# A four-layer graph network on one core: fp32 lookups in the ranking stage, and 75 of 100 chunks of products moved to the GIN stage

## The chip, the cores and the metric

The kernel runs on one core of a Trainium2 chip. The metric is the time of one execution on the device, in microseconds, and lower is better. It is given as the median of several runs. The profile comes from one further execution.

## What is computed

The reference runs four graph layers on 50000 nodes with 256 features and 12500 edges, each followed by a residual sum and a layer norm. Only the start of the first layer matters here:

```python
msgs = edge_vals[:, None] * x[edge_col]
agg = jax.ops.segment_sum(msgs, edge_row, num_segments=n)
h = (1.0 + eps[0]) * x + agg
h = _bn_relu(h @ W1 + b1, g1, be1)
...
```

The batch norm needs the mean and variance of `h @ W1` over all nodes. The kernel gets them from the Gram matrix of h, with a column of ones beside it, before any product with W1 is made. Write c for the scaled input (1 + eps) x. Then h = c + agg, and the Gram matrix of h is the sum of the products of c with itself (the input's own products) and of terms that differ from zero only at nodes with an edge.

## The kernel before, in words

Every engine has its own program, and stages follow one another with a barrier between them. Inside a stage, `run_stages` (lines 892 to 907) writes out each engine's order by hand: at turn t of the loop, a step with lag l works on tile t - l. The steps of one turn stand in the order of the list. The loop is unrolled by four (RING), with some turns ahead of it and behind it written out.

The **ranking stage** (`rank`, lines 374 to 586) finds the place of each edge in the order by source and in the order by destination. It has 100 tiles of 125 edges. For each tile:

- DVE makes one-hot rows of the high and the low byte of both keys (line 473), and compares keys inside the tile (line 485).
- PE turns the one-hot rows (lines 532 and 533), looks the counts so far up (`find`, line 544) and adds this tile to the counts in PSUM (`count_in`, line 553).
- ACT copies the table of counts out of PSUM (`copy_table`, line 436), copies the turned one-hot rows (`copy_hot`, line 449), and rounds the table to bf16 (`round_table`, line 442). DVE subtracts what was rounded from the table, which gives a second bf16 part (`table_rest`, line 510). A lookup therefore takes two bf16 products for each of the two keys and each of two halves: eight matmuls.
- DVE picks the looked-up count (line 494) and makes the places (line 503). POOL scatters the edge's record to its place in both orders (line 178, two indirect DMAs for each tile).

Beside each tile, the same stage handles one chunk of 500 rows of x. SP loads it (line 415, 448 KB and 52 KB), ACT scales it (`scale`, line 456), SP stores it to H (line 421), and PE adds its own products to the Gram matrix (`moments`, line 564). These are eight fp32 matmuls, four row groups by two column halves; the second half leaves out the columns that symmetry gives, and line 459 and line 570 fill them in at the end. There are two slots for chunks. A load into a slot waits until the slot was scaled (line 413). A scaling waits for its load, for the slot's store two chunks ago and for the products of the chunk before (lines 453 to 455).

A short stage (`segments`, line 590) follows. Then comes the **GIN stage** (`gin_edges`, lines 656 to 778), again with 100 tiles of 125 edges, now in the order by source, and one more step for the leading segment. For each tile POOL scatters the finished rows of the tile three back (line 178) and gathers the rows of x at both ends (line 174, `xd` and `xs`). ACT scales both (lines 699 and 705). DVE sums along segments and makes the rows to store (lines 727, 736, 743, 751 and 757). PE adds the terms of the edges to the Gram matrix (line 774, two fp32 matmuls with 257 columns). SP issues nothing in this stage. POOL may gather tile t once ACT has used the buffers of tile t - 4, and it may scatter a tile once DVE has made its row.

The stage `moments` (line 788) turns the Gram matrix into scales and shifts, and the layer's matrix products follow.

## Time and profile before

| what | value |
|---|---|
| median of 3 runs | 4693.48 us (4684.24 to 4694.18) |
| profiled execution | 4682.8 us |
| span of its trace | 4681.1 us |
| ranking stage, first own scaling to the next stage's first instruction | 141.78 to 592.64 us |
| GIN stage, first gather to last scatter | 618.51 to 1089.82 us |
| PE busy over the span | 3446.2 us (74%) |
| DVE, ACT, POOL busy | 72%, 57%, 63% |

The span is the time between the first and the last instruction of the trace. The two stages that change take about a fifth of it. Shares over the whole span say little about them, so the prediction reads each stage by itself. In the rows, "PEclk" is the clock that was granted to TensorE as a share of 2.4 GHz, and "DMA share" is the mean busy share of the 16 DMA engines. An fp32 matmul leaves two records, each with a weight load before it.

### The profile page before, as it was taken

The numbers are of one execution on the slowest core, as the hardware profiler recorded it, in microseconds if no ns is written. First come the engines' busy times: TensorE is split into PE (matmuls) and PEld (weight loads), VectorE is DVE, ScalarE is ACT, GpSimd is POOL, SyncE is SP. The second block draws the span as 40 slices with busy tenths as digits, with TensorE's granted clock in tenths as the row PEclk, the third lists the DMA queues.
The fourth block names the chain that finished last, engine by engine and source line by source line (L and its number), as shares of the span: only waits on it lengthen the run. The fifth ranks groups of instructions, "written<-read, shape, count | busy, mean of one in ns | idle before, by whom it ended". The sixth has DMA issues, their size and how long they took to land. (4 is left out here: it accounts for less than half of the span.)

```text
span 4681.1 us, 93016 instructions
## 1 busy us (share of the span) xinstructions
PE 3446.2 (74%) x17524; PEld 2582.1 (55%) x17524; DVE 3387.5 (72%) x12137; ACT 2690.7 (57%) x6436; POOL 2931.9 (63%) x2825
## 2 busy tenths in 40 slices
PE   4999924447999997777777767777779857760488
PEld 2799912225888884555555545555568734430365
DVE  7788833334556558999999989989955576650698
ACT  0688712223666667888888858878844335540376
POOL 0466668884433436777777768888777636667576
PEclk9999955557999998999999978778789979995799
DMA  1788823333444448888888843333345446653344
GB/s 42 194 235 237 222 65 80 79 80 100 163 158 166 158 153 247 261 261 261 261 262 262 262 141 96 98 99 99 97 118 128 108 118 188 187 162 83 93 135 118
DMA packets 450182, 734.79 MB, mean 157 GB/s; under 512 B 171320, under 2 KB 284846, under 8 KB 450029
## 3 DMA queue, kind: packets, MB, share of 16 engines
q1 hardware_dynamic: 276204, 571.18, 40.4%
q0 software_dynamic: 173824, 162.17, 14.5%
q14 instruction: 131, 1.07, 0.1%
q8 instruction: 23, 0.38, 0.0%
HBM read 351.68 MB, written 389.16 MB: 158 GB/s over the span
## 5 line engine op out<-in xcount | busy, mean ns | idle before, releaser
L1208 PE MATMUL nodes_xp<-w_self,nodes_x3T 128*125 128x256 f32 x1600 | 448.5, 403 | 232.0 <-DVE nodes_elu L1314 231.9
L1080 POOL TENSOR_TENSOR mlp_r_parts<-mlp_r,mlp_r_parts 128x500 fp32r<-128x500 f32 x200 | 253.6, 1268 | 406.2 <-ACT mlp_r_parts L1066 397.3
L1344 POOL TENSOR_SCALAR nodes_x<-nodes_u,nodes_r,nodes_nm 125x256 f32<-125x256 f32 x800 | 447.8, 573 | 79.2 <-DVE nodes_nm L1307 79.2
L1208 PEld LDWEIGHTS nodes_xp<-w_self,nodes_x3T 128*125 128x125 f32 x1600 | 268.4, 187 | 312.4 <-issue 196.3
L774 PE MATMUL gram<-gin_both,gin_am 125*128 125x257 f32 x404 | 205.2, 663 | 267.7 <-DVE gin_both L757 267.7
L1352 POOL TENSOR_TENSOR nodes_v<-nodes_elu,nodes_x 125x512 f32<-125x512 f32 x200 | 253.6, 1268 | 222.8 <-DVE nodes_elu L1314 221.6
L1105 DVE BATCH_NORM_STATS2 mlp_stats<-mlp_y 128x500 f32 (+1 forms) x200 | 136.2, 681 | 254.9 <-ACT mlp_y L1056 254.9
L774 PEld LDWEIGHTS gram<-gin_both,gin_am 125*128 125x128 f32 x404 | 117.8, 321 | 355.0 <-issue 336.5
L178 POOL DMA_INDIRECT by_src<-rank_recs,rank_place x100 | 119.7, 1197 | 288.1 <-DVE rank_recs L504 287.5
L1019 PE MATMUL mlp_y<-mlp_hT,mlp_w 128*128 128x500 f32 x1200 | 298.8, 398 | 1.3 <-DVE mlp_hT L1096 0.8
L1019 PE MATMUL mlp_y<-mlp_r_parts,mlp_w 128*128 128x500 f32 x1200 | 287.4, 388 | 0.8 <-ACT mlp_y L1056 0.8
L564 PE MATMUL gram<-rank_xc 125*128 125x257 f32 (+1 forms) x1600 | 279.1, 328 | 0.0
L564 PEld LDWEIGHTS gram<-rank_xc 125*128 125x128 f32 x1600 | 249.2, 191 | 22.4
L1064 ACT ACTIVATE mlp_r<-mlp_y,affine 128x500 f32<-128x500 f32 x200 | 153.9, 769 | 182.2 <-PE mlp_y L1019 182.2
L727 DVE SCALAR_TENSOR_TENSOR gin_acc<-gin_acc,same,gin_msg 125x256 f32<-125x256 f32 x100 | 48.4, 484 | 286.9 <-ACT gin_msg L699 207.8
L1019 PEld LDWEIGHTS mlp_y<-mlp_r_parts,mlp_w 128*128 128x128 f32 x1200 | 225.2, 188 | 47.3 <-POOL mlp_r_parts L1080 1.1
L1221 ACT ACTIVATE nodes_z<-nodes_y,affine 128x250 f32<-128x250 f32 x400 | 216.3, 588 | 51.8 <-ACT nodes_r L784 39.1
L1019 PEld LDWEIGHTS mlp_y<-mlp_hT,mlp_w 128*128 128x128 f32 x1200 | 219.7, 190 | 41.2 <-DVE mlp_hT L1096 1.0
L178 POOL DMA_INDIRECT out<-att_fin,write x101 | 123.8, 1226 | 187.9 <-DMA att_fin<-G 182.7
L699 ACT ACTIVATE gin_msg<-gin_xd,srec 125x256 f32<-125x256 f32 x100 | 50.7, 507 | 310.4 <-DMA gin_xd<-x,other 310.4
L1240 ACT ACTIVATE nodes_x<-nodes_u,nodes_nm,nodes_r 125x256 f32<-125x256 f32 x400 | 219.1, 601 | 0.0
L1328 DVE TENSOR_SCALAR nodes_out<-nodes_v,nodes_mv,nodes_r 125x256 f32<-125x256 f32 x400 | 209.7, 564 | 6.7 <-ACTq L1261 6.7
(406 smaller groups left out, 11689.4 us busy)
## 6 DMA issues: line engine op xcount, KB each, us to landing
X<-nodes_x SPq DMA_DIRECT2D x200, 448.0 KB
Y<-mlp_y SPq DMA_DIRECT2D x100, 500.0 KB
nodes_y<-Y SPq DMA_DIRECT2D x100, 500.0 KB
rank_xin<-x SPq DMA_DIRECT2D x100, 448.0 KB
XP<-rank_xc SPq DMA_DIRECT2D x100, 448.0 KB
mlp_h<-XP SPq DMA_DIRECT2D x100, 448.0 KB
nodes_x<-x SPq DMA_DIRECT2D x100, 448.0 KB
out<-nodes_out SPq DMA_DIRECT2D x100, 448.0 KB
```

What stands on the lines that cost most here:

```text
L178: self.pool.indirect_dma_start(table, bass.IndirectOffsetOnAxis(index, 0), rows, None, bounds_check=self.bound, oob_is_err=False).then_inc ...
L564: mm = pe.matmul(gram[:, m, 128 * m:F + 1], xc[:, s, j, 128 * m:128 * m + 128], xc[:, s, j, 128 * m:F + 1], start=False, stop=True, skip_g ...
L774: mm = pe.matmul(gram[:, m, 0:F + 1], am[:, s, 128 * m:128 * m + 128], both[:, s, 0:F + 1], start=False, stop=True, skip_group_check=True)
L1019: mm = pe.matmul(out[:, m, 0:CH], w[:, a, k, 128 * m:128 * m + 128], rows[:, s, b, k, :], start=((k, a, b) == terms[0]), stop=((k, a, b) = ...
L1064: act.activation(r[:, s, m, :], y1[:, m, 0:CH], ACT.Relu, bias=aff[:, 1, m:m + 1], scale=aff[:, 0, m:m + 1]).then_inc(s_r, 1)
L1080: pool.tensor_tensor(rp[:, s, 1, m, :], r[:, s, m, :], rp[:, s, 0, m, :], ALU.subtract).then_inc(s_rp, 1)
L1208: pe.matmul(xp[:, b, j, :], x3T[:, s, k, P * j:P * j + P], w_self[:, k, 0:F], start=(k == 0), stop=False)
L1221: act.activation(z[:, s, m, :], y[:, c, m, HC * h:HC * h + HC], ACT.Relu, bias=aff[:, 3, m:m + 1], scale=aff[:, 2, m:m + 1]).then_inc(s_z, 1)
L1240: act.activation(x3[:, at.slot(LONG), j, :], u[:, s, j, :], ACT.Identity, bias=nm[:, s, 2, j:j + 1], scale=r[:, s, 2, j:j + 1]).then_inc(s ...
L1328: dve.tensor_scalar(out[:, s, j, :], v[:, s, j, :], mv2[:, s, j, 0:1], r2[:, s, j:j + 1], ALU.subtract, ALU.mult).then_inc(s_out, 1)
L1344: pool.tensor_scalar(dst[:, s, j, :], u[:, s, j, :], r[:, s, k, j:j + 1], nm[:, s, k, j:j + 1], ALU.mult, ALU.add).then_inc(done, 1)
L1352: pool.tensor_tensor(v[:, s, :, :], el[:, s, :, :], x3[:, at.slot(LONG), :, :], ALU.add).then_inc(s_v, 1)
```

## The change

The rounding step, the subtraction and the table of bf16 parts go. The table's copy gets four slots, the turned one-hot rows are kept in fp32, and a lookup is four fp32 matmuls. Loads, scalings and stores of all 100 chunks stay in the ranking stage. There, PE makes the own products of the first 25 chunks only; the scalings after those wait for all 25. A new helper, `run_two_parts`, writes a stage out with one list of steps up to a tile and another from there. In the GIN stage, the first three of every four tiles take one chunk each. SP loads it again from x, ACT scales it into a buffer of its own, and PE adds its products with all 257 columns for both halves. There is one buffer for the load and one for the scaled chunk.

```diff
--- before.py
+++ after.py
@@ -38,6 +38,7 @@
 CH = 4 * P
 NCH = N // CH
 KH = F // 128
+LATE = 75
 EPS = 1e-5
 ALPHA = 0.2
 H1, C1 = 4, 64
@@ -380,16 +381,15 @@
     ph = Phase(nc, "rank")
     hot = ph.sb("hot", [P, RING, 2, 2, 256], BF16)
     keyb = ph.sb("keyb", [P, RING, 2, 128])
-    hotT = ph.sb("hotT", [128, RING, 2, 2, P], BF16)
-    table = ph.sb("table", [128, 2, 2, 2, 256])
-    table_bf = ph.sb("table_bf", [128, RING, 2, 2, 2, 256], BF16)
+    hotT = ph.sb("hotT", [128, RING, 2, 2, P])
+    table = ph.sb("table", [128, RING, 2, 2, 256])
     junk = ph.sb("junk", [P, 4, 256])
     parts = ph.sb("parts", [P, RING, 2, 2])
     place = ph.sb("place", [P, RING, 2], I32)
     recs = ph.sb("recs", [P, RING, RC])
     keyf = env["keyf"]
     upper = ph.sb("upper", [128, 128])
-    s_upper, s_lower, s_high, s_low = ph.sem("upper"), ph.sem("lower"), ph.sem("table_rounded"), ph.sem("table_rest")
+    s_upper, s_lower = ph.sem("upper"), ph.sem("lower")
     xin = ph.sb("xin", [P, 2, 4, F])
     xc = ph.sb("xc", [P, 2, 4, F + 4])
     tab = ph.ps("tab", [128, 2, 512])
@@ -430,17 +430,10 @@
             act.wait_ge(s_one, 2)
 
             def copy_table(at):
-                b = at.slot(2)
+                s = at.slot(RING)
                 wait(act, s_count, at.count(1))
-                wait(act, s_low, at.count(1, -1))
-                act.copy(table[:, b, :, :, :].rearrange("p k h n -> p k (h n)"), tab[:, :, :]).then_inc(s_tab, 1)
-
-            def round_table(at):
-                s, b = at.slot(RING), at.slot(2)
-                act.wait_ge(s_tab, at.count(1, 1))
                 wait(act, s_look, at.count(1, 1 - RING))
-                act.copy(table_bf[:, s, 0, :, :, :].rearrange("p k h n -> p (k h n)"),
-                         table[:, b, :, :, :].rearrange("p k h n -> p (k h n)")).then_inc(s_high, 1)
+                act.copy(table[:, s, :, :, :].rearrange("p k h n -> p k (h n)"), tab[:, :, :]).then_inc(s_tab, 1)
 
             def copy_hot(at):
                 s = at.slot(RING)
@@ -454,8 +447,16 @@
                 wait(act, s_h[s], at.uses(2, 32))
                 wait(act, s_gr, at.count(1, -1))
                 act.activation(xc[:, s, :, 0:F], xin[:, s, :, :], ACT.Copy, scale=env["onep"][0:P, :]).then_inc(s_xc, 1)
-            run_stages(act, [(1, copy_table), (1, copy_hot), (1, round_table), (0, scale)], T)
-            act.wait_ge(s_gr, T)
+
+            def scale_only(at):
+                s = at.slot(2)
+                act.wait_ge(s_x[s], at.uses(2, 32, 32))
+                wait(act, s_h[s], at.uses(2, 32))
+                act.wait_ge(s_gr, NCH - LATE)
+                act.activation(xc[:, s, :, 0:F], xin[:, s, :, :], ACT.Copy, scale=env["onep"][0:P, :]).then_inc(s_xc, 1)
+            run_two_parts(act, [(1, copy_table, copy_table), (1, copy_hot, copy_hot), (0, scale, scale_only)],
+                          T, NCH - LATE)
+            act.wait_ge(s_gr, NCH - LATE)
             act.copy(upper[:, :], gram[:, 0, 128:F]).then_inc(s_upper, 1)
 
         @block.vector
@@ -503,14 +504,7 @@
                 dve.tensor_tensor(place[:, s, :], parts[:, s, :, 0], parts[:, s, :, 1], ALU.add).then_inc(s_place, 1)
                 dve.tensor_copy(recs[:, s, :], env["rec"][:, at.col, :].rearrange("p o r -> p (o r)")).then_inc(s_place, 1)
 
-            def table_rest(at):
-                s, b = at.slot(RING), at.slot(2)
-                dve.wait_ge(s_high, at.count(1, 1))
-                wait(dve, s_look, at.count(1, 1 - RING))
-                dve.tensor_tensor(table_bf[:, s, 1, :, :, :].rearrange("p k h n -> p (k h n)"),
-                                  table[:, b, :, :, :].rearrange("p k h n -> p (k h n)"),
-                                  table_bf[:, s, 0, :, :, :].rearrange("p k h n -> p (k h n)"), ALU.subtract).then_inc(s_low, 1)
-            run_stages(dve, [(4, find), (0, one_hot), (4, places), (1, same_before), (2, table_rest)], T)
+            run_stages(dve, [(4, find), (0, one_hot), (4, places), (1, same_before)], T)
 
         @block.tensor
         def _(pe):
@@ -536,13 +530,12 @@
             def find(at):
                 s, b = at.slot(RING), at.slot(2)
                 pe.wait_ge(s_hotT, at.count(1, 1))
-                pe.wait_ge(s_low, at.count(1, 1))
+                pe.wait_ge(s_tab, at.count(1, 1))
                 wait(pe, s_found, at.count(2, -2))
                 for key in range(2):
                     for half in range(2):
-                        for part in range(2):
-                            mm = pe.matmul(look[:, b, key, :], hotT[:, s, key, half, :], table_bf[:, s, part, key, half, :],
-                                           start=(half + part == 0), stop=(half + part == 2))
+                        mm = pe.matmul(look[:, b, key, :], hotT[:, s, key, half, :], table[:, s, key, half, :],
+                                       start=(half == 0), stop=(half == 1))
                 mm.then_inc(s_look, 1)
 
             def count_in(at):
@@ -564,7 +557,7 @@
                         mm = pe.matmul(gram[:, m, 128 * m:F + 1], xc[:, s, j, 128 * m:128 * m + 128], xc[:, s, j, 128 * m:F + 1],
                                        start=False, stop=True, skip_group_check=True)
                 mm.then_inc(s_gr, 1)
-            run_stages(pe, [(1, turn), (3, find), (1, count_in), (1, moments)], T)
+            run_two_parts(pe, [(1, turn, turn), (3, find, find), (1, count_in, count_in), (1, moments, None)], T, NCH - LATE)
 
             pe.wait_ge(s_upper, 1)
             pe.matmul(gram[:, 1, 0:128], upper[:, :], env["ident"][:, :], start=False, stop=True, skip_group_check=True).then_inc(s_lower, 1)
@@ -661,13 +654,36 @@
     msg, hs = ph.sb("msg", [P, RING, F]), ph.sb("hs", [P, RING, F])
     acc, lead = ph.sb("acc", [P, RING, F]), ph.sb("lead", [P, F])
     am, both, hrow = ph.sb("am", [P, RING, F]), ph.sb("both", [P, RING, F + 4]), ph.sb("hrow", [P, RING, F])
+    xin, xc = ph.sb("xin", [P, 4, F]), ph.sb("xc", [P, 4, F + 4])
+    s_xl, s_xc, s_xg = ph.sem("x_loaded"), ph.sem("x_scaled"), ph.sem("x_gram")
+    x_v = d["x"].rearrange("(c p j) f -> c p j f", p=P, j=4)
     cps = ph.ps("carried", [P, 512])
     s_d, s_s, s_sc = ([ph.sem(f"{n}{k}") for k in range(RING)] for n in ("dst_rows", "src_rows", "stored"))
     (s_msg, s_hs, s_acc, s_lead, s_am, s_row, s_both, s_gr, s_init, s_c) = (
         ph.sem(n) for n in ("message", "scaled", "summed", "lead_summed", "emitted", "rows_ready", "both", "gram",
                             "init", "carried"))
 
+    PER = LATE * RING // T
+
+    def chunk_of(at):
+        return at.uses(RING, PER, NCH - LATE + at.slot(RING))
+
+    def done_before(at, per=1, plus=0):
+        return at.uses(RING, PER * per, at.slot(RING) * per + plus)
+
+    def three_of_four(step):
+        return lambda at: step(at) if at.slot(RING) < PER and not at.is_lead else None
+
     with nc.Block() as block:
+        @block.sync
+        def _(sp):
+            @three_of_four
+            def load_chunk(at):
+                wait(sp, s_xc, done_before(at))
+                for a, n in CUTS:
+                    sp.dma_start(xin[a:a + n, :, :], x_v[bass.ds(chunk_of(at), 1), a:a + n, :, :].rearrange("o p j f -> (o p) j f")).then_inc(s_xl, 16)
+            run_stages(sp, [(0, load_chunk)], T)
+
         @block.gpsimd
         def _(pool):
             dram = Rows(ph, pool, N)
@@ -703,14 +719,21 @@
                 act.wait_ge(s_s[s], at.uses(RING, 16, 16))
                 wait(act, s_both, at.count(1, 1 - RING))
                 act.activation(hs[:, s, :], xs[:, s, :], ACT.Copy, scale=env["onep"][0:P, :]).then_inc(s_hs, 1)
-            run_stages(act, [(1, message), (1, scaled)], T + 1)
+
+            @three_of_four
+            def scale_chunk(at):
+                act.wait_ge(s_xl, done_before(at, 32, 32))
+                wait(act, s_xg, done_before(at))
+                act.activation(xc[:, :, 0:F], xin[:, :, :], ACT.Copy, scale=env["onep"][0:P, :]).then_inc(s_xc, 1)
+            run_stages(act, [(1, message), (1, scaled), (3, scale_chunk)], T + 1)
 
         @block.vector
         def _(dve):
             dve.memset(acc[:, RING - 1, :], 0.0).then_inc(s_init, 1)
             dve.memset(lead[:, :], 0.0).then_inc(s_init, 1)
             dve.memset(both[:, :, F:F + 4], 1.0).then_inc(s_init, 1)
-            dve.wait_ge(s_init, 3)
+            dve.memset(xc[:, :, F:F + 4], 1.0).then_inc(s_init, 1)
+            dve.wait_ge(s_init, 4)
 
             def add(at):
                 s = at.slot(RING)
@@ -774,7 +797,17 @@
                     mm = pe.matmul(gram[:, m, 0:F + 1], am[:, s, 128 * m:128 * m + 128], both[:, s, 0:F + 1],
                                    start=False, stop=True, skip_group_check=True)
                 mm.then_inc(s_gr, 1)
-            run_stages(pe, [(2, carry_over), (4, moments)], T + 1)
+
+            @three_of_four
+            def chunk_moments(at):
+                pe.wait_ge(s_xc, done_before(at, 1, 1))
+                for j in range(4):
+                    for m in range(KH):
+                        mm = pe.matmul(gram[:, m, 0:F + 1], xc[:, j, 128 * m:128 * m + 128], xc[:, j, 0:F + 1],
+                                       start=False, stop=True, skip_group_check=True)
+                mm.then_inc(s_xg, 1)
+            pe.wait_ge(s_init, 4)
+            run_stages(pe, [(2, carry_over), (4, moments), (4, chunk_moments)], T + 1)
     ph.end()
 
 
@@ -905,6 +938,34 @@
         for lag, step in steps:
             if 0 <= t - lag < total:
                 step(At(0, unroll, t - lag))
+
+
+def run_two_parts(eng, steps, total, split, unroll=RING, behind=4):
+
+    most = max(lag for lag, _, _ in steps)
+
+    def alone(t):
+        for lag, early, late in steps:
+            step = early if t - lag < split else late
+            if 0 <= t - lag < total and step is not None:
+                step(At(0, unroll, t - lag))
+    head = unroll * -(-(most + behind) // unroll)
+    middle, rest = unroll * (split // unroll), unroll * -(-(split + most) // unroll)
+    for t in range(head):
+        alone(t)
+    with eng.Fori(head // unroll, middle // unroll) as turn:
+        for a in range(unroll):
+            for lag, early, _ in steps:
+                early(At(turn, unroll, a - lag))
+    for t in range(middle, rest):
+        alone(t)
+    with eng.Fori(rest // unroll, total // unroll) as turn:
+        for a in range(unroll):
+            for lag, _, late in steps:
+                if late is not None:
+                    late(At(turn, unroll, a - lag))
+    for t in range(unroll * (total // unroll), total + most):
+        alone(t)
 
 
 def run_unrolled(eng, steps, total, ring=RING):
```

## Rows read from the trace of the kernel before

**Rows 1.** Busy time of each engine in two stretches (columns PE, PEld, DVE, ACT, POOL, PEclk, DMA, GB/s)

```profile
450.00:582.00 132.00, 132.00 (x1023) 123.50 (x1022) 111.47 (x500) 104.37 (x119) 81.45 (x61) 1.00 0.85 229
618.00:1087.00 469.00, 203.05 (x396) 116.16 (x397) 182.00 (x502) 101.54 (x200) 377.38 (x300) 0.50 0.32 79
```

**Rows 2.** Timeline of PE, one ranking tile (start us, us, engine, line, out<-in)

```profile
176.88 0.27 PE L532 MATMUL rank_hT<-ident_bf,rank_hot 125*128 125x125 bf16 x2
...
177.32 1.04 PE L544 MATMUL rank_look<-rank_table_bf,rank_hotT 128*125 128x256 bf16 x8
178.20 0.60 PE L553 MATMUL rank_tab<-rank_hot 125*128 125x256 bf16 x4
178.64 2.79 PE L564 MATMUL gram<-rank_xc 125*128 125x257 f32 x16
181.27 0.27 PE L532 MATMUL rank_hT<-ident_bf,rank_hot 125*128 125x125 bf16 x2
```

**Rows 3.** Timeline of ACT: the scalings of tiles 2, 19, 25 and 99

```profile
149.75 1.15 ACT L456 ACTIVATE rank_xc<-rank_xin,onep 125x1024 f32<-125x1024 f32 x1 [0.62 <-DMA rank_xin<-x]
...
223.37 1.15 ACT L456 ACTIVATE rank_xc<-rank_xin,onep 125x1024 f32<-125x1024 f32 x1 [0.43 <-DMA rank_xin<-x]
...
249.33 1.15 ACT L456 ACTIVATE rank_xc<-rank_xin,onep 125x1024 f32<-125x1024 f32 x1
...
574.79 1.15 ACT L456 ACTIVATE rank_xc<-rank_xin,onep 125x1024 f32<-125x1024 f32 x1 [0.46 <-DMA rank_xin<-x]
```

**Rows 4.** Waits of ACT, 150 to 225 us (us in total, times, longest)

```profile
ACT rank_xc L456 <- DMA rank_xin<-x: 12.2, 18, 1.1
```

**Rows 5.** Busy time of each engine, 150 to 225 us

```profile
150.00:225.00 75.00, 75.00 (x581) 70.00 (x581) 63.63 (x289) 61.55 (x70) 43.17 (x32) 1.00 0.89 240
```

**Rows 6.** Groups of the ranking stage by shape (busy us, mean ns of one, idle before)

```profile
L510 DVE TENSOR_TENSOR rank_table_bf<-rank_table,rank_table_bf 128x1024 bf16<-128x1024 f32 x100 | 121.9, 1219 | 0.0
...
L456 ACT ACTIVATE rank_xc<-rank_xin,onep 125x1024 f32<-125x1024 f32 x100 | 114.9, 1149 | 42.7 <-DMA rank_xin<-x 41.7 <-issue 0.3
L442 ACT CAST rank_table_bf<-rank_table 128x1024 bf16<-128x1024 f32 x100 | 104.9, 1049 | 0.0
...
L436 ACT COPY rank_table<-rank_tab 128x1024 f32<-128x1024 f32 x100 | 99.4, 994 | 0.0
...
L449 ACT COPY rank_hotT<-rank_hT 128x500 bf16<-128x500 bf16 x100 | 57.6, 576 | 42.0 <-PE rank_rows L533 41.0
```

**Rows 7.** Timeline of SP, one ranking tile: its store and the next load

```profile
176.62 1.65 SPq L421 DMA_DIRECT2D XP<-rank_xc  x2
...
178.48 1.98 SPq L415 DMA_DIRECT2D rank_xin<-x  x2
```

**Rows 8.** Timeline of DVE: the first instruction of the stage after ranking

```profile
592.64 0.06 DVE L611 MEMSET seg_next<- 125x4 f32 x1 [8.79 <-PEq L157]
```

**Rows 9.** Timeline of the GIN stage, one tile

```profile
1075.83 0.42 DVE L751 TENSOR_TENSOR gin_hrow<-gin_acc,gin_hs 125x256 f32<-125x256 f32 x1
1076.00 0.51 ACT L705 ACTIVATE gin_hs<-gin_xs,onep 125x256 f32<-125x256 f32 x1 [0.71 <-DMA gin_xs<-x,node]
...
1077.12 2.05 PE L774 MATMUL gram<-gin_both,gin_am 125*128 125x257 f32 x4 [2.86 <-DVE gin_both L757]
1078.03 1.23 POOL L178 DMA_INDIRECT XP<-gin_hrow,write  x1 [0.30 <-issue]
1079.23 0.51 ACT L699 ACTIVATE gin_msg<-gin_xd,srec 125x256 f32<-125x256 f32 x1 [2.73 <-DMA gin_xd<-x,other]
```

**Rows 10.** Timeline of SP and ACT, the first loads of the ranking stage

```profile
137.81 1.61 SPq L415 DMA_DIRECT2D rank_xin<-x  x4
...
141.78 1.15 ACT L456 ACTIVATE rank_xc<-rank_xin,onep 125x1024 f32<-125x1024 f32 x1 [2.69 <-DMA rank_xin<-x]
```

**Rows 11.** Busy time of each engine in two stretches of later stages

```profile
2860.00:2880.00 20.00, 15.91 (x57) 11.80 (x57) 17.24 (x80) 17.35 (x52) 16.31 (x13) 0.67 0.39 101
...
3820.00:3840.00 20.00, 15.12 (x65) 9.20 (x65) 13.64 (x62) 11.15 (x43) 11.10 (x10) 1.00 0.67 187
```

## The prediction

> **What bounds the kernel now.** I read first the busy times by stage, to see which engine is full in the two stages that change. In the ranking stage PE is: 132.00 of 132 us, at full clock (granted 1.00), while DVE and ACT have gaps. In the GIN stage it is POOL: 377.38 us in 300 issues, and each issue has 0.3 us before it that nothing explains, so 377 + 90 = 467 of the 469 us; PE is 43% busy, at a granted clock of 0.50, which is 1.2 GHz [rows 1]. GIN takes 4.67 us a tile.
>
> Next, PE's timeline for one ranking tile: turns from 176.88, the eight lookups from 177.32, the counts from 178.20, the input's own products from 178.64 to 181.27 [rows 2]. So a tile costs 4.39 us: turns 0.44, lookups 0.88, counts 0.44, own products 2.63. From the scaling of tile 25 to that of tile 99 the stage moves at (574.79 - 249.33)/74 = 4.40 us a tile [rows 3].
>
> Then a view that decides more than PE's row: what ACT's scaling waits for. From 150 to 225 us it waited 18 times, 12.2 us in all, for the load of its input, and PE was not what held it [rows 4]. These starts are set by a ring of their own: a slot is scaled, SP issues its store and then the next load into it, the load lands, the slot is scaled again. With two slots, tiles 2 to 19 went (223.37 - 149.75)/17 = 4.33 us apart [rows 3]. That ring is only 0.07 us faster than the stage. In the same stretch the DMA engines were 0.89 busy, at 240 GB/s [rows 5].
>
> **The change part by part.** (a) *Lookups in fp32.* Eight bf16 matmuls become four fp32 ones with 256 columns. Price: own products are eight fp32 matmuls with 257 or 129 columns, 193 on average, in 2.63 us [rows 2], so 0.329 us each, 1.70 ns a column; 256 columns take 0.436, four 1.75 us: 0.87 more than 0.88. Same engine and type, so I hold this within 0.1 us. In the first 25 tiles, which keep their own products, PE is full: 25 x 0.87 = +21.7 us.
>
> (b) *The bf16 parts leave*: ACT's rounding 1.05 us and DVE's subtraction 1.22 a tile [rows 6]. Priced at nothing: PE covers both early, the ring late. If both covers went, 1.05 would be the more that ACT gives. The lookup then waits for the table's copy, which the counts of the same tile have waited for already.
>
> (c) *75 tiles lose their own products.* PE needs 4.39 - 2.63 + 0.87 = 2.63 us; ACT 0.99 + 0.58 + 1.15 = 2.72 [rows 6]; DVE 63.63/75 x 4.33 - 1.22 = 2.45, POOL 43.17/75 x 4.33 = 2.49 [rows 5]. None of these is next. The ring is: loads, scalings and stores all stay, since H must be written, and nothing in it is shortened (a store of 1.65 us and a load of 1.98 us of issuing per tile are SP's own, [rows 7]). So late tiles cost 4.33 instead of 4.40: 74 x 0.07 = -5 us. That is the change's whole gain here, where PE's row alone promises 1.76 a tile.
>
> (d) *Hand-over and end.* Scaling tile 25 now waits for all of the first 25 products, with the table copy of the next tile queued behind it on ACT; the ring stands meanwhile. From 0 to one half of its trip (4.33): I take +2. At the end the last product block is gone between the last scaling (574.79) and the next stage (592.64) [rows 3, 8]: -2.6, bounds -2.6 and 0. Ranking: 21.7 - 5 + 2 - 2.6 = +16 us.
>
> (e) *GIN gets 75 chunks*, in three of four tiles: per chunk two loads on SP (idle there; 512 KB again from x), a scaling of 1.15 us on ACT behind the tile's two activations, and eight full-width fp32 matmuls on PE, 8 x 257 x 1.70 ns = 3.5 us at full clock. POOL, the bound, gets nothing. What matters is whether ACT's new waits reach it. POOL's write at 1078.03 needs the row that DVE finished at 1075.83 + 0.42: 1.8 us of slack; behind the second activation (to 1076.51) ACT is free until 1079.23, 2.7 us, of which the scaling takes 1.15 [rows 9]. So a chunk may start 1.57 us late without touching the next message, and 1.57 + 1.8 = 3.4 us late without touching POOL. The two chunk buffers are single: a chunk follows its predecessor after scaling plus load. No GIN chunk load is in the trace; the nearest is the first in ranking, issued from 137.81 and scaled at 141.78, 3.97 us [rows 10]. GIN's own DMA share is 0.32 [rows 1], so 4 to 5.5 us: a cycle of 5.2 to 6.7. I take 5.7, near the first because it is the measured one. PE's side (1.15 + 3.5 + 0.3 = 4.95) is shorter. The second chunk is then 1.0 us late and the third 2.1, inside 3.4, and the chunkless fourth tile catches up (3 x 5.7 = 17.1 of 18.7). Hidden, mostly. At 6.4 a group of four costs 19.2 instead of 18.7: 25 x 0.5 = +13. Bounds 0 and +13, taken +6. Of PE's wait for a scaling the next tile's moments are behind; DVE asks for those only tiles later.
>
> Sum: 16 + 6 = +22. The profiled execution took 4682.8 us (span 4681.1), 10.7 below the median of 4693.48; so 4705 on its scale, 4715 on the median's.
>
> **Two rules against the rows.** In GIN PE has 0.50 all through; in attention it is 0.80 busy (15.91 of 20) and gets 0.67, elsewhere 0.76 busy (15.12 of 20) and 1.00 [rows 1, 11]. Busy share alone does not settle it, so both appear below. The Trainium skill, "TensorE: Matmul & The Clock Gate", section "HAM oscillation — how this bites in real kernels", has bursts that wait for DMA between them run each at the low clock; by it the sum would be rival three's. Rows 11 bear it out in part.
>
> For the ring the rows say 240 GB/s at 0.89 [rows 5]. The Trainium skill, "DMA: Bandwidth & Descriptors", section "Specifications", gives about 358 GB/s a core; by that figure 1.024 MB a tile would take an estimated 2.9 us, the late tiles would gain 74 x 1.43 = 106 us more and the time would be near 4609. Rows 5 speak against it.
>
> **Rivals.** One, *faster*: the ring, freed of PE, fills the DMA engines. Place: late ranking tiles. Floor: 0.89 x 4.33 = 3.85 us; 74 x 0.48 = -35, so 4680. For: 11% of DMA time is free. Against: tiles 2 to 19 already ran with nothing but the ring ahead of them. It decides below about 4.03 us a tile, where 74 x 0.30 = 22. Halfway, at 4.15, it is 4715 - 13 = 4702: no change. Two, *GIN comes through*: gathers land later beside 448 KB loads, and the first chunk of a group meets PE at 1.2 GHz. L774's four matmul records take 2.05 us there [rows 9], so 0.51 each with the last one's tail; twice the full-clock price is 0.44. Sixteen take 7.0 to 8.2, say 7.5, and a tile's own four 1.9. Then the second chunk starts 7.5 + 1.15 + 0.2 - 4.67 = 4.2 us late, 0.8 beyond the slack: 25 x 0.8 = +20 above mine, and with late gathers twice that: 4727 to 4765. Three, *PE stays at half clock*: four tiles need 3 x 7.5 + 4 x 1.9 = 30.1 us against 18.7, 25 x 11.4 = +285, about 5000. Against: a PE that is full gets 1.00 in ranking [rows 1].
>
> **Numbers.** Forecast (4703 to 4726) 0.57; rival two 0.21; rival three 0.03; no change (ring halfway) 0.12; rival one 0.07. About 0.2% (9.4 us) is what a measurement tells from no change. Faster 0.07, same 0.12, slower 0.81. The range takes the forecast, most of the halfway case and most of rival two: 4697 to 4760.
>
> **What would show it.** Ranking's PE period 5.26 for 25 tiles, then scalings 4.33 apart, each released by its load; PE under 65% busy there; the next stage's first instruction near 609. Under 4.1 apart is rival one. In GIN, tiles 4.67 to 4.75 apart, POOL without waits for DVE rows; many such waits are rival two, a clock near 0.5 with PE full is three. I am wrong if the late tiles run near 2.7, or if GIN gets shorter.

## The result and the profile after

The change costs time: 4727.14 us (median, 4719.87 to 4728.36) against 4689.64 of the kernel before (4684.24 to 4694.18; one run more than in the table above, whose median was 4693.48), a ratio of 1.0077 with a 95% interval of 1.006 to 1.0095. The profiled execution took 4728.17 us, its span is 4726.4: 45.3 more than the span before, some 8 more than the 37.5 by which the medians differ.

Three points cut a span into its stages: ranking begins with its first scaling and ends with the next stage's first DVE instruction, GIN runs from its first gather to its last write. Before, ranking goes from 141.78 to 592.64 [rows 8, 10], 450.9 us; after, from 142.96 to 604.66, 461.7. GIN goes from 471.3 to 503.5. So of 45.3 us, 1.2 came ahead of ranking, **10.8 in ranking, 32.2 in GIN**, and 1 elsewhere.

PE's timeline of one early ranking tile after, which answers to [rows 2]:

```profile
267.45 1.89 PE L537 MATMUL rank_look<-rank_table,rank_hotT 128*125 128x256 f32 x8
269.18 0.60 PE L546 MATMUL rank_tab<-rank_hot 125*128 125x256 bf16 x4
269.62 2.79 PE L557 MATMUL gram<-rank_xc 125*128 125x257 f32 x16
272.25 0.27 PE L526 MATMUL rank_hT<-ident_bf,rank_hot 125*128 125x125 bf16 x2
```

The lookups take 269.18 - 267.45 = 1.73 us where they took 0.88; the rest stands as it was. ACT's scalings of tiles 5, 24, 25, 26, 27 and 99 answer to [rows 3]; in brackets stands how long the engine had stood idle, and what released it:

```profile
163.26 1.15 ACT L449 ACTIVATE rank_xc<-rank_xin,onep 125x1024 f32<-125x1024 f32 x1
...
262.88 1.15 ACT L449 ACTIVATE rank_xc<-rank_xin,onep 125x1024 f32<-125x1024 f32 x1
...
272.53 1.15 ACT L456 ACTIVATE rank_xc<-rank_xin,onep 125x1024 f32<-125x1024 f32 x1 [4.30 <-PE gram L557]
...
274.95 1.16 ACT L456 ACTIVATE rank_xc<-rank_xin,onep 125x1024 f32<-125x1024 f32 x1
...
280.60 1.15 ACT L456 ACTIVATE rank_xc<-rank_xin,onep 125x1024 f32<-125x1024 f32 x1 [3.11 <-DMA rank_xin<-x]
...
589.93 1.15 ACT L456 ACTIVATE rank_xc<-rank_xin,onep 125x1024 f32<-125x1024 f32 x1 [1.77 <-DMA rank_xin<-x]
```

Early tiles are (262.88 - 163.26)/19 = 5.24 us apart, late ones (589.93 - 280.60)/72 = 4.30, each released by its load. Tile 25 waits for all early products; the other slot is loaded by then, and tile 26 follows after 2.42. The busy times by stage, in the order of [rows 1] (early tiles, late tiles, GIN's first 30 us, all of GIN):

```profile
142.00:273.00 131.00, 130.65 (x847) 115.35 (x846) 65.47 (x388) 66.03 (x76) 53.45 (x45) 0.99 0.75 202
273.00:604.00 331.00, 229.55 (x1362) 166.14 (x1360) 205.27 (x1200) 189.01 (x226) 184.84 (x156) 0.97 0.87 232
630.00:660.00 30.00, 15.64 (x50) 11.99 (x51) 9.64 (x29) 9.39 (x16) 22.13 (x18) 0.67 0.48 124
630.00:1135.00 505.00, 390.18 (x1595) 314.42 (x1596) 186.16 (x507) 178.02 (x276) 378.68 (x302) 0.94 0.57 150
```

In GIN POOL does as much as before, 378.68 us, in 505 instead of 469: it now waits. PE's clock there rose from 0.50 [rows 1] to 0.94. The waits in GIN after its first five microseconds (us in total, times, longest):

```profile
ACT gin_xc L727 <- DMA gin_xin<-x: 121.8, 46, 5.6
...
PE gram L806 <- ACT gin_xc L727: 105.1, 72, 3.0
...
POOL XP L179 <- DVE gin_hrow L774: 42.0, 26, 8.3
ACT gin_xc L727 <- PE gram L806: 41.7, 11, 4.7
...
DVE gin_acc L745 <- PE gin_carried L789: 7.8, 1, 7.8
```

How a late load comes through to POOL can be followed through one chunk, here the one with the longest load (6.31 us from its issue to its scaling), in GIN's timeline:

```profile
808.19 1.15 ACT L727 ACTIVATE gin_xc<-gin_xin,onep 125x1024 f32<-125x1024 f32 x1 [2.82 <-DMA gin_xin<-x]
809.51 0.82 SPq L684 DMA_DIRECT2D gin_xin<-x  x2
815.82 1.15 ACT L727 ACTIVATE gin_xc<-gin_xin,onep 125x1024 f32<-125x1024 f32 x1 [5.62 <-DMA gin_xin<-x]
816.87 0.49 ACT L715 ACTIVATE gin_msg<-gin_xd,srec 125x256 f32<-125x256 f32 x1
817.49 0.48 DVE L750 SCALAR_TENSOR_TENSOR gin_acc<-gin_acc,same,gin_msg 125x256 f32<-125x256 f32 x1 [5.82 <-ACT gin_msg L715]
817.89 0.42 DVE L774 TENSOR_TENSOR gin_hrow<-gin_acc,gin_hs 125x256 f32<-125x256 f32 x1
818.62 1.23 POOL L179 DMA_INDIRECT XP<-gin_hrow,write  x1 [2.62 <-DVE gin_hrow L774]
```

The scaling frees the single input buffer, SP issues the next load right behind it, and ACT stands at the next scaling until that load is there, with the next message (L715) queued behind. DVE waits for the message, POOL for DVE's row.

GIN's own parts are told by three of POOL's writes, of tiles 10, 95 and 100, beside its first gather (the one of tile 99 is shown too, for its wait). Before:

```profile
618.51 1.24 POOL L174 DMA_INDIRECT gin_xd<-x,other  x1 [29.11 <-SPq L670]
...
1073.45 1.23 POOL L178 DMA_INDIRECT XP<-gin_hrow,write  x1 [0.30 <-issue]
...
1089.82 1.22 POOL L178 DMA_INDIRECT XP<-gin_hrow,write  x1 [1.12 <-DVE gin_hrow L751]
```

and after:

```profile
630.29 1.24 POOL L175 DMA_INDIRECT gin_xd<-x,other  x1 [28.84 <-issue]
...
688.82 1.24 POOL L179 DMA_INDIRECT XP<-gin_hrow,write  x1 [0.30 <-issue]
...
1110.02 1.23 POOL L179 DMA_INDIRECT XP<-gin_hrow,write  x1 [0.30 <-issue]
...
1132.28 1.25 POOL L179 DMA_INDIRECT XP<-gin_hrow,write  x1 [8.33 <-DVE gin_hrow L774]
1133.84 1.19 POOL L179 DMA_INDIRECT XP<-gin_hrow,write  x1 [0.30 <-issue]
```

With tile 10 at 674.46 before, the start grew from 55.95 to 58.53 us (+2.6), the 85 tiles of the middle from 398.99 to 421.20 (4.694 to 4.955 a tile, +22.2), the end from 16.37 to 23.82 (+7.4).

### The profile page after: what moved, and what is told of

Read it like the earlier page. It is cut to its first block and busy times, and to the rows that moved or that the text cites. A ratio compares the mean times of both kernels' runs of the same rounds, so it can differ in the third digit from the quotient of the medians.

```text
span 4726.4 us, 93403 instructions
## 1 busy us (share of the span) xinstructions
PE 3559.2 (75%) x17524; PEld 2658.5 (56%) x17524; DVE 3292.1 (70%) x12038; ACT 2665.9 (56%) x6411; POOL 2907.1 (62%) x2825
## 5 line engine op out<-in xcount | busy, mean ns | idle before, releaser
L806 PE MATMUL gram<-gin_xc 125*128 125x257 f32 x1200 | 304.1, 411 | 105.1 <-ACT gin_xc L727 105.1
L806 PEld LDWEIGHTS gram<-gin_xc 125*128 125x128 f32 x1200 | 238.9, 204 | 170.2 <-ACT gin_xc L727 134.8
L537 PE MATMUL rank_look<-rank_table,rank_hotT 128*125 128x256 f32 x800 | 196.7, 390 | 0.0
L727 ACT ACTIVATE gin_xc<-gin_xin,onep 125x1024 f32<-125x1024 f32 x75 | 85.8, 1145 | 163.7 <-DMA gin_xin<-x 121.8
L179 POOL DMA_INDIRECT out<-self_out,write x101 | 123.6, 1223 | 76.6 <-ACT self_out L1024 72.7
```

Source lines behind the costliest of these rows:

```text
L179: self.pool.indirect_dma_start(table, bass.IndirectOffsetOnAxis(index, 0), rows, None, bounds_check=self.bound, oob_is_err=False).then_inc ...
L537: mm = pe.matmul(look[:, b, key, :], hotT[:, s, key, half, :], table[:, s, key, half, :], start=(half == 0), stop=(half == 1))
L806: mm = pe.matmul(gram[:, m, 0:F + 1], xc[:, j, 128 * m:128 * m + 128], xc[:, j, 0:F + 1], start=False, stop=True, skip_group_check=True)
```

## The experiments

All are measured against the kernel before on the same chip. Stage lengths (us) are cut as above; an early and a late ranking tile are the distance of scalings, GIN's tile that of writes 10 to 95, its end the last five writes. The diffs are excerpts: index and semaphore lines that follow from them are left out.

| kernel | ratio, 95% interval | ranking | early, late tile | GIN | its tile | its end |
|---|---|---|---|---|---|---|
| before | 1 | 450.9 | 4.35, 4.40 | 471.3 | 4.694 | 16.4 |
| after | 1.0077, 1.006 to 1.0095 | 461.7 | 5.24, 4.30 | 503.5 | 4.955 | 23.8 |
| gin_three_loads | 1.0053, 1.0036 to 1.007 | 468.0 | 5.23, 4.39 | 483.1 | 4.712 | 22.6 |
| rank_four_slots | 1.0059, 1.0036 to 1.0081 | 444.5 | 5.24, 4.10 | 503.9 | 4.949 | 26.4 |
| move_only | 1.0054, 1.0033 to 1.0074 | 444.8 | 4.38, 4.33 | 503.2 | 4.925 | 26.3 |
| fp32_only | 1.017, 1.0148 to 1.0191 | 534.7 | 5.20, 5.24 | 472.5 | 4.700 | 16.5 |
| gin_three_both | 1.0042, 1.0027 to 1.0058 | 465.7 | 5.22, 4.35 | 481.4 | 4.706 | 21.9 |
| before_four_slots | 0.999, 0.9976 to 1.0004 | 450.8 | 4.39, 4.39 | 472.6 | 4.706 | 16.5 |
| rings_bf16 | 0.9948, 0.9934 to 0.9963 | 421.9 | 4.39, 4.03 | 480.6 | 4.711 | 20.7 |
| rings_fp32 | 1.0009, 0.9993 to 1.0026 | 440.8 | 5.24, 4.05 | 479.7 | 4.700 | 20.6 |
| two_of_four | 1.0083, 1.0063 to 1.0103 | 488.3 | 5.24, mixed | 481.3 | 4.730 | 23.3 |
| gin_chunks_sooner | 1.0041, 1.0026 to 1.0056 | 463.5 | 5.22, 4.32 | 479.0 | 4.699 | 17.8 |
| rings_bf16_sooner | 0.9969, 0.995 to 0.9987 | 419.8 | 4.39, 4.00 | 477.0 | 4.699 | 17.6 |

Four of these kernels have the same ranking code (after, the two gin_three and gin_chunks_sooner): 461.7 to 468.0 us. One profile tells this stage to some 6 us. GIN repeats better: 503.2 to 503.9 in the three kernels with the change's own GIN code, though its end alone is 23.8 to 26.4 in them.

My theory of GIN was the chain of its single chunk buffer: scaling, load, scaling. Against it stood gathers that land late beside the loads, and PE's products that hold the next scaling. Of ranking it was a ring of two slots that sets the late tiles; against it, DMA engines that are full anyway, and the work on ACT and DVE.

**gin_three_loads.** Three input buffers for GIN's chunks:

```diff
-    xin, xc = ph.sb("xin", [P, 4, F]), ph.sb("xc", [P, 4, F + 4])
+    xin, xc = ph.sb("xin", [P, 3, 4, F]), ph.sb("xc", [P, 4, F + 4])
-                wait(sp, s_xc, done_before(at))
+                wait(sp, s_xc, done_before(at, 1, -2))
-                act.wait_ge(s_xl, done_before(at, 32, 32))
+                act.wait_ge(s_xl[s], at.uses(RING, 32, 32))
```

> The changed kernel with three load buffers for the chunks in the GIN stage, each with its own semaphore, in place of one; nothing else. Theory (chunk chain): with one buffer a chunk can't be loaded before the one ahead is scaled, the scalings are 6.60 us apart, and 75 x 6.60 = 495 us is what the stage takes. With three buffers the chain is scaling plus PE's products, about 5 us, and the stage goes back to POOL's 4.67 us a tile: 470 to 480 us from first gather to last scatter instead of about 504, the total about 4697 (4690 to 4706). Rival one (the loads' traffic makes gathers land later, whenever they are issued): the stage stays above 495 us, total 4720 to 4730. Rival two (PE at half clock): the wait of ACT's scaling moves from the load to PE's products, tiles stay above 5 us apart.

GIN fell from 503.5 to 483.1 us, a little short of the 470 to 480 expected; the total, 4716.6, missed its range, in part because ranking came out 6.3 us longer in this profile. Its waits:

```profile
ACT gin_xc L729 <- PE gram L808: 65.4, 42, 3.9
...
POOL XP L179 <- DVE gin_hrow L776: 19.2, 17, 7.3
```

No scaling waits for a load any more, the tile is back at 4.712, and POOL's wait for rows fell from 42.0 to 19.2. So 20 of GIN's 32 us hung on the single input buffer, that is on the chain scaling, load, scaling. The same 75 loads beside the gathers do not hold POOL in the middle. Scalings now wait for PE to free the single scaled buffer, 65.4 us, which costs nothing in the middle. The rest is at the two ends.

**rank_four_slots.** Four slots instead of two in the ranking stage (the slot numbers and one semaphore for each slot follow from it):

```diff
-    xin = ph.sb("xin", [P, 2, 4, F])
-    xc = ph.sb("xc", [P, 2, 4, F + 4])
+    xin = ph.sb("xin", [P, 4, 4, F])
+    xc = ph.sb("xc", [P, 4, 4, F + 4])
-                wait(sp, s_xc, at.count(1, -1))
+                wait(sp, s_xc, at.count(1, -3))
-            run_stages(sp, [(2, store), (0, load)], NCH)
+            run_stages(sp, [(4, store), (0, load)], NCH)
```

> The changed kernel with four slots for chunks of x in the ranking stage (four input buffers, four scaled buffers, a store issued with the load that takes over its slot), in place of two; GIN as in the changed kernel. Theory (the ring of two slots is bound by its round trip): late tiles fall from 4.31 us apart to near the mean DMA busy time of 3.85 us, early tiles stay at 5.24, the stage is 27 to 34 us shorter, total 4693 to 4700. Rival (the DMA engines' own throughput sets 4.31): late tiles stay within 0.1 us of 4.31, total 4720 to 4730.

The late tiles went from 4.30 to 4.10 us, ranking from 461.7 to 444.5: 17 us shorter where the theory had 27 to 34 and tiles near 3.85, and the total of 4713.5 lies between the two forecasts. Busy times of its late tiles, and their scalings (tiles 27 and 99):

```profile
300.00:560.00 260.00, 188.95 (x1125) 136.34 (x1126) 171.16 (x1000) 157.68 (x188) 149.11 (x125) 0.97 0.91 250
```

```profile
277.59 1.18 ACT L456 ACTIVATE rank_xc<-rank_xin,onep 125x1024 f32<-125x1024 f32 x1
...
572.99 1.15 ACT L456 ACTIVATE rank_xc<-rank_xin,onep 125x1024 f32<-125x1024 f32 x1 [1.81 <-DMA rank_xin<-x]
```

So it was a ring of two slots that held the late tiles. With four the scaling still waits for its load, at a DMA share of 0.91 and 250 GB/s: the next bound is on the side of loads and stores, 0.2 us further on, not PE's 2.63. Two things could be that bound. The DMA engines are 0.91 busy; and SP, which issues loads and stores in one order, waits for no semaphore any more between 300 and 555 us, so that one issue stands right behind the other:

```profile
402.02 1.76 SPq L421 DMA_DIRECT2D XP<-rank_xc  x2
404.10 2.01 SPq L415 DMA_DIRECT2D rank_xin<-x  x2
406.36 1.75 SPq L421 DMA_DIRECT2D XP<-rank_xc  x2
```

Issuing the 448 KB load takes SP 1.30 us on the mean of tiles 30 to 95 (0.34 to 2.23), where it took 0.87 in the change. Whether full DMA engines make the issue longer, or SP's own order sets the 4.10, no run separates.

**move_only.** The 75 products move, the lookups stay in bf16 (rounding, subtraction and eight matmuls as before):

```diff
-                        mm = pe.matmul(look[:, b, key, :], hotT[:, s, key, half, :], table[:, s, key, half, :],
+                        for part in range(2):
+                            mm = pe.matmul(look[:, b, key, :], hotT[:, s, key, half, :], table_bf[:, s, part, key, half, :],
```

> The changed kernel with the lookups as before: rounding, subtraction and eight bf16 matmuls; the 75 chunks stay moved to GIN. Theory: late tiles stay at 4.31 us, since the ring of loads and stores sets them and not PE; early tiles go from 5.24 to 4.37; the ranking stage is 25 x 0.87 = 21 us shorter than in the changed kernel, total about 4706 (4700 to 4710). Rival (fp32 lookups also relieve ACT and DVE in the late tiles): late tiles above 4.4 us, total 4712 or more.

Ranking takes 444.8 us, 6.1 less than before and 16.9 less than in the changed kernel (21 were expected); GIN 503.2, as in the changed kernel. Its scalings of tiles 27 and 99:

```profile
261.15 1.15 ACT L464 ACTIVATE rank_xc<-rank_xin,onep 125x1024 f32<-125x1024 f32 x1 [1.41 <-DMA rank_xin<-x]
...
572.53 1.15 ACT L464 ACTIVATE rank_xc<-rank_xin,onep 125x1024 f32<-125x1024 f32 x1 [1.17 <-DMA rank_xin<-x]
```

Late tiles are (572.53 - 261.15)/72 = 4.325 us apart with ACT's rounding and DVE's subtraction in them: taking those two out bought nothing. Taking 2.63 us of PE work out of each of 75 tiles bought 6 us in all, and GIN paid 32 for it.

**fp32_only.** The kernel before with fp32 lookups, nothing moved:

```diff
-                        for part in range(2):
-                            mm = pe.matmul(look[:, b, key, :], hotT[:, s, key, half, :], table_bf[:, s, part, key, half, :],
+                        mm = pe.matmul(look[:, b, key, :], hotT[:, s, key, half, :], table[:, s, key, half, :],
```

> The kernel before with fp32 lookups alone: no rounding, no subtraction, four fp32 matmuls, nothing moved to GIN. Theory: PE stays full, every one of 100 tiles takes 5.24 us, the ranking stage is about 85 us longer, total about 4775 (4768 to 4782). Rival (the removed work of ACT and DVE was part of what set the tile): less than 70 us longer.

```profile
200.00:650.00 450.00, 450.00 (x2919) 399.25 (x2919) 231.79 (x1376) 226.31 (x258) 203.53 (x172) 1.00 0.74 198
```

That line, the busy times in the middle of ranking, shows PE without a gap. Ranking is 83.8 us longer, 0.84 a tile: the price of the fp32 lookup wherever PE is the bound. In the changed kernel 75 tiles hide it.

**gin_three_both.** Three scaled buffers as well, so that neither loads nor PE's products hold a chunk:

```diff
-    xin, xc = ph.sb("xin", [P, 3, 4, F]), ph.sb("xc", [P, 4, F + 4])
+    xin, xc = ph.sb("xin", [P, 3, 4, F]), ph.sb("xc", [P, 3, 4, F + 4])
-                wait(act, s_xg, done_before(at))
+                wait(act, s_xg, done_before(at, 1, -2))
```

> The changed kernel with three load buffers and three buffers of scaled chunks in the GIN stage. With three load buffers alone the stage took 483 us, 12 more than in the kernel before, and ACT's scaling waited 42 times for PE's products of the chunk ahead (65 us). Theory (a one-buffer chain through PE is what is left): these waits go, and the stage is back at 471 to 475 us. Rival (traffic of the chunks' loads makes the gathers land later): it stays at 480 us or more. The ranking stage as in the changed kernel, 462 to 468 us, so the total is 4697 to 4706 by the theory, 4708 to 4716 by the rival.

GIN is 481.4 us, 1.7 less than with the loads alone, and the total 4712.3: by the numbers this is the rival's outcome and not the theory's. By place it is neither, for the middle was whole already. What is left over the 471.3 of before is 3.6 us at the start, 1.0 in the middle and 5.5 at the end. PE's, DVE's and POOL's timelines at the end:

```profile
1109.87 3.63 PE L809 MATMUL gram<-gin_xc 125*128 125x257 f32 x16
1113.34 0.59 PE L791 MATMUL gin_carried<-gin_acc,carry 125*125 125x256 f32 x2
1114.07 0.42 DVE L747 TENSOR_TENSOR gin_acc<-gin_carried,gin_lead 125x256 f32<-125x256 f32 x1 [6.01 <-PE gin_carried L791]
1115.13 1.25 POOL L179 DMA_INDIRECT XP<-gin_hrow,write  x1 [6.56 <-DVE gin_hrow L776]
```

The matmul that carries the last sum over (L789 after, L791 here) stands on PE's queue behind a chunk's sixteen records. Before, only a tile's own four records could stand ahead of it. DVE waits 6.0 us for it and POOL 6.6.

**before_four_slots.** The edit of rank_four_slots on the kernel before.

> The kernel before with four slots for chunks of x in the ranking stage in place of two. Theory (PE bounds that stage at 4.39 us a tile and the ring of loads and stores only runs level with it): ACT's waits for loads go, the tiles stay 4.39 us apart, the total within 0.2% of the kernel before. Rival (the ring was the bound there too): tiles 4.1 to 4.2 us apart, the total 20 to 29 us lower.

0.999 (0.9976 to 1.0004), ranking 450.8 against 450.9, and none of the scalings of tiles 27 to 99 waits for a load, where 48 did before. Where PE is full, its ring's slack is worth nothing. The move and the slots belong together: each alone leaves the other bound standing.

**rings_bf16 and rings_fp32.** rank_four_slots and gin_three_both together, with bf16 lookups as in move_only, and with the fp32 ones of the change.

> The changed kernel with lookups as before (bf16 parts), four slots in the ranking stage, and three load and three scaled buffers in GIN. Theory: early tiles 4.38 us, late ones 4.10 as with four slots and fp32, the ranking stage 430 us (451 before), GIN 471 to 475, the total 15 to 22 us below the kernel before, 4664 to 4672 beside 4686. Rival: with ACT at 3.8 and DVE at 3.7 us a tile the late tiles don't get below 4.25, and the total is level with the kernel before.

> The changed kernel, with fp32 lookups, with four slots in the ranking stage and three load and three scaled buffers in GIN. Theory: early tiles 5.24 us, late ones 4.10, the ranking stage 445 us, GIN 471 to 475, the total 2 to 8 us below the kernel before. Rival: freed of ACT's and DVE's work the late tiles go to 3.9, and it equals the bf16 form with the same buffers.

rings_bf16 beats both kernels: 4667.79 us against 4689.77, ratio 0.9948 (0.9934 to 0.9963). Ranking gains 29.0, more than the 21 expected, and GIN gives back 9.3, where at most 4 were expected: the total came as forecast because the two offset each other. Busy times of its late ranking tiles:

```profile
300.00:540.00 240.00, 149.20 (x1065) 112.70 (x1063) 222.84 (x1019) 205.00 (x237) 146.26 (x120) 0.86 0.92 251
```

DMA again 0.92. SP waits once there, for 0.4 us: its issuing stands as a possible bound here too. rings_fp32 comes out at the kernel before, 1.0009 (0.9993 to 1.0026): its ranking is 18.9 us longer, 25 early tiles by 0.85 being 21. The fp32 lookups are pure cost in both pairs (18.9 us here, 461.7 - 444.8 = 16.9 between move_only and the changed kernel); the move pays with both rings wide.

**two_of_four.** A smaller move, 50 chunks, two in each four GIN tiles, single buffers as in the change:

```diff
-LATE = 75
+LATE = 50
```

> The changed kernel with 50 chunks moved in place of 75: two of every four tiles take one, still with one load buffer and one scaled buffer. Theory (chunk chain of 6.60 us each): 50 x 6.60 = 330 us, well under POOL's 470, so the GIN stage is 471 to 485 us from first gather to last scatter, without more buffers. In ranking 25 more tiles at 5.24 instead of 4.31: 23 us longer than in the changed kernel. Total 4720 to 4732, level with the changed kernel. Rival (each chunk costs POOL's gathers its share of DMA time): GIN loses two thirds of the 32 us, so 492 us, total near 4740.

GIN is 481.3 us, its tile 4.730: two chunks of 6.6 us fit into four tiles of 4.7, three do not. That is the chain of one buffer a second time, with no buffer added. Its end is as long as the change's, 23.3. And 25 more early tiles at 5.24 make ranking 488.3, so the sum is no better, 1.0083.

**gin_chunks_sooner and rings_bf16_sooner.** Chunks earlier in ACT's and PE's order, so that the last one is done before the carried sum is wanted (three buffers each, on the changed kernel and on rings_bf16):

```diff
-            run_stages(act, [(1, message), (1, scaled), (3, scale_chunk)], T + 1)
+            run_stages(act, [(1, message), (1, scaled), (1, scale_chunk)], T + 1)
-            run_stages(pe, [(2, carry_over), (4, moments), (4, chunk_moments)], T + 1)
+            run_stages(pe, [(2, carry_over), (4, moments), (2, chunk_moments)], T + 1)
```

> The changed kernel with three load and three scaled buffers in GIN, and each chunk's scaling and products two turns sooner (ACT at lag 1, PE at lag 2 in place of 3 and 4). With those buffers the stage was 481 us: in its middle the tiles were 4.71 us apart as before (4.69), but the last five writes took 21.9 us in place of 16.4, since the matmul of the carried sums stood on PE behind two blocks of chunk products, and DVE waited 6.0 us for it. Theory: that wait goes, the last five writes take 16 to 18 us, the stage 474 to 478 us, the total 3 to 7 us under the form with late chunks. Rival (the 6 us come from the half clock at the end, not from the order): the last five writes stay above 20 us.

> The best form so far (bf16 lookups, four slots in ranking, three load and three scaled buffers in GIN) with the chunks two turns sooner. Theory: ranking 422 to 425 us, GIN 474 to 478, the total 4662 to 4668, 20 to 27 us below the kernel before. Rival: what the end gains comes back at the start, where the first message waits behind the first chunk; then level with the form with late chunks, 22 us below.

POOL's last three writes in gin_chunks_sooner:

```profile
1106.68 1.41 POOL L179 DMA_INDIRECT XP<-gin_hrow,write  x1 [0.30 <-issue]
...
1110.20 1.25 POOL L179 DMA_INDIRECT XP<-gin_hrow,write  x1 [2.11 <-DVE gin_hrow L776]
1111.76 1.19 POOL L179 DMA_INDIRECT XP<-gin_hrow,write  x1 [0.30 <-issue]
```

The end shrank from 21.9 to 17.8 us (16.4 before the change): the carried matmul's place was its cause. Of that, 2.4 reached the stage, since the start came out longer by 2. The time as a whole does not tell it from gin_three_both (1.0041 and 1.0042), and rings_bf16_sooner, 4673.3 us where 4662 to 4668 was expected, is not better than rings_bf16 (intervals overlap).

## Why the prediction was right, and where it was not

The forecast of slower held, and 4727 lies in the range. But it lies 12 us above the number and outside the forecast's own band of 4703 to 4726, at the foot of rival two's 4727 to 4765, which the range had taken in. Some of that is luck: the sum was +22 and the medians differ by 37.5 (the two profiles by 45.3), and ranking, in this profile, fell 5 us short of its term while GIN ran 26 over, so that one miss hid part of the other. By its steps:

(a) **Lookups**, +0.87 a tile in 25: fp32_only measured 0.84, the early tiles here 5.24 against 4.39. Tile 25's scaling came 272.53 - 249.33 - 1.18 = 22.0 us later, hand-over included, where I had 21.7 + 2.

(b) **The parts that leave**, nothing: so in move_only.

(c) **Late tiles** by the ring: right, with 73 of 73 scalings released by their loads. From 25 to 99 they went 317.40 us instead of 325.46, -8.1 against -5; the second loaded slot after the hand-over (2.42 instead of a whole trip) is in that. rank_four_slots showed the ring to be the cause. PE's share there is 69% (229.55 of 331), not under 65.

(d) **End**: 14.7 us from the last scaling to the next stage instead of 17.85, -3.1 for -2.6. Ranking as a whole +10.8, against +16; the other executions of this code have +13 to +17, so no more than the scatter of one profile stands between them.

(e) **GIN** is the term that was mis-sized: +6, bounds 0 and +13, measured **+32.2**. The mechanism that I named is the right one: a chunk follows its predecessor after scaling plus load, ACT's wait passes through the slack of 3.4 us to POOL. The length of the cycle was wrong. I took 5.7 us a chunk because 3.97 was the one measured landing; the 75 scalings are 6.60 apart. Most of the gap is the load: in the 46 cases where a scaling waited for it, the load took 5.09 us on the mean from its issue to its scaling (3.96 to 6.31), and those scalings are 6.40 behind their predecessors. That alone is the 6.4 of my upper bound, +13. The rest I had left out of the cycle: 11 scalings waited for PE to free the single scaled buffer (6.88 apart), a side that I had put at 4.95 and dropped, and 17 waited for neither but came behind the tile's own activations on ACT (6.97). By my own formula a group of four costs 3 x 6.60 = 19.8 instead of 18.7 us, 25 x 1.1 = +28; the middle has +22, and gin_three_loads takes 20 of the 32 away again. The landing that I used came from a load with nothing of this stage beside it [rows 10], and so it was a lower bound taken for the middle. My upper bound of +13 put the cycle at 6.4, below the 6.7 that I had written in the same paragraph.

The second slip is a queue that I did not walk down. I named the next tile's moments behind PE's wait, and left out the carried matmul, once at the stage's end: +7.4 there, of which gin_chunks_sooner gives 4.2 back from its neighbour's 21.9.

**The rivals.** One, a ring that fills the DMA engines: not with two slots. With four it goes to 4.00 to 4.10 us, where I had put halfway 4.15 and a floor of 3.85. The Trainium skill, "DMA: Bandwidth & Descriptors", section "Specifications", gives about 358 GB/s a core. The late tiles with four slots show 250 to 251 GB/s at a busy share of 0.91 to 0.92, so the estimate of 2.9 us a tile from that page finds no support here. Two, GIN comes through: its sign and size are what came, its mechanism is not. It had a PE at 1.2 GHz fall behind; PE was granted 0.94 in GIN, and a chunk's records take 3.63 us, not 7.5. Its other half, gathers that land late, holds no tile of the middle back (gin_three_loads). Three, PE at half clock: it fell. PE went from 0.50 to 0.94 in this stage, with 0.67 in the first 30 us alone. The Trainium skill, "TensorE: Matmul & The Clock Gate", section "HAM oscillation — how this bites in real kernels", would have bursts that wait for DMA run at the low clock. Here ACT waited 121.8 us for loads, and PE behind it 105.1 us in 72 waits, none over 3.0, at a granted 0.94; before, PE waited 266.7 us in 98 for DVE at 0.50. In that section's own example the waits are longer than here, so the stage is no test of the rule. Nor are [rows 11], where I saw it borne out in part: from 2860 to 2880 us no wait of PE ends on a DMA.

**Left open.** GIN's start is 3 to 6 us longer in the kernels with three chunk buffers. Pacing their first loads behind the messages would tell how much of it the burst of loads costs; it was not tried. How much of the load's 5.09 us is sharing with the gathers, and how much the load's own, was not isolated either, nor whether DMA engines or SP's issuing bound the ring of four.

## What to carry to other kernels

When a step moves into a stage whose bound engine it never touches, work out its own chain there: with one buffer it is load plus work, times the number of steps, against the stage's length. Take the load's landing from a load that runs beside the same traffic, or carry the upper bound into the sum. Then walk every in-order queue behind the new step to the stage's last instruction, for a one-off like a carried sum pays the whole step once; and before work is taken off the fullest engine, look what stands right behind it (here a ring only 0.07 us faster) and widen that first.

## What was not expected of the hardware

The 512 KB chunk load took 3.97 us from its issue to its scaling where it was the first of ranking [rows 10]. Beside GIN's gathers and writes it takes 5.09 on the mean of the 46 loads that a scaling waited for, at a DMA share of only 0.57; the issue comes 0.17 behind the scaling that frees the buffer (809.51 after 808.19 + 1.15). And with three loads at the stage's start the first gather lands late. In gin_three_both POOL issues it at 635.28 and ACT has its row only at 644.61:

```profile
635.28 1.24 POOL L175 DMA_INDIRECT gin_xd<-x,other  x1 [29.22 <-issue]
```

```profile
644.61 0.51 ACT L716 ACTIVATE gin_msg<-gin_xd,srec 125x256 f32<-125x256 f32 x1 [47.35 <-DMA gin_xd<-x,other]
```

That is 9.3 us; before, the message came 4.1 after its gather (618.51 to 622.61). All six kernels with three load buffers have 8.8 to 9.9 us, the seven others 4.1 to 4.7, and gin_three_loads differs from the change (4.6) by those buffers alone. The busy times of the first 5 us, after and in gin_three_both, show the DMA engines full only there (columns as in [rows 1]):

```profile
630.30:635.30 5.00, 0.00 (x0) 0.00 (x0) 0.00 (x0) 0.41 (x1) 4.09 (x4) 0.50 0.60 154
```

```profile
635.30:640.30 5.00, 0.00 (x0) 0.00 (x0) 0.00 (x0) 0.00 (x0) 4.09 (x4) 0.50 0.95 256
```

So the burst of loads goes with the late gather in every kernel; that sharing the DMA engines is the way it acts was not isolated.
